# Third mask added by the vector engine, scan decays in a PSUM bank, first norm scaled on ACT, group norm centred by TensorE

**Profiler page.** How to read it: one execution, slowest core, us unless ns; L and a number is a source line. 1 busy time by engine, 2 the same in 40 slices (tenths; PEclk the granted TensorE clock), 3 DMA queues, 4 the chain that set the end, 5 groups by cost and what they waited for, 6 DMA issues and landing times.

```text
span 1670.5 us, 49107 instructions
## 1 busy us (share of the span) xinstructions
PE 1495.8 (90%) x21688; PEld 1145.4 (69%) x21688; DVE 1030.6 (62%) x1865; ACT 660.4 (40%) x1395; POOL 658.3 (39%) x604
## 2 busy tenths in 40 slices
PE   6877999898999999899999989999998989987665
PEld 4655777676777777677777767677776767765443
DVE  1255665776666576665767576666657766663732
ACT  2323444524443452444444343444445344432221
POOL 1043524435252443525253352535245352523510
PEclk9889999999999999999999999999999999997888
DMA  7030412204041230403132140403113040401300
GB/s 281 11 49 19 62 22 37 55 18 75 21 62 21 37 57 15 76 21 62 21 49 47 20 69 21 75 21 61 23 30 60 20 75 21 52 9 20 46 7 8
DMA packets 74403, 73.35 MB, mean 44 GB/s; under 512 B 28496, under 2 KB 63440, under 8 KB 73808
## 3 DMA queue, kind: packets, MB, share of 16 engines
q1 hardware_dynamic: 74192, 70.23, 22.6%
HBM read 32.45 MB, written 4.19 MB: 22 GB/s over the span
## 4 chain that ended last, share of the span: by engine, by line
PE 72%; DVE 12%; ACT 7%; issue 5%; POOL 2%; DMA 0%; POOLq 0%; DVEq 0%; ACTq 0%
PE pw L398 24%; PE pw L376 12%; PE pw L598 7%; PE pw L382 6%; PE pw L592 5%; PE pw L542 3%; DVE mx L1088 3%; PE pw L505 3%; PE pw L387 2%; ACT ptA L825 2%; DVE ab L1238 2%; PE pw L535 2%; PE pw L712 2%; ACT qz L849 2%; DVE a L1179 1%
## 5 line engine op out<-in xcount | busy, mean ns | idle before, releaser
L1238 DVE TENSOR_TENSOR_SCAN ab<-wS,ab 128x260 f32<-128x260 f32 x256 | 256.9, 1054 | 23.9 <-ACT ab L936 23.5
L1052 POOL TENSOR_TENSOR ab<-ab,kvrg 128x512 f32<-128x512 f32 x128 | 161.1, 1259 | 178.8 <-DVE ab L1238 178.8
L1018 POOL TENSOR_TENSOR ab<-big,kvrg 128x512 f32<-128x512 f32 x128 | 184.2, 1439 | 23.0 <-DMA big<-kvrg 23.0
L1088 DVE TENSOR_REDUCE mx<-pw 128x16 f32<-128x1024 f32 (+1 forms) x128 | 150.1, 1213 | 38.6 <-PE pw L398 37.2
L1041 POOL TENSOR_TENSOR big<-big,xaB 128x512 f32<-128x512 f32 x80 | 92.8, 1177 | 139.6 <-DVE big L1217 139.6
L592 PE MATMUL pw<-tA,wb 128*128 128x256 f32 x512 | 126.9, 398 | 0.7 <-DVE tA L1183 0.7
L376 PE MATMUL pw<-big,wb 128*128 128x256 f32 x512 | 126.1, 390 | 0.2 <-ACT kvrg L906 0.2
L1003 POOL TENSOR_TENSOR vtmp_A<-mv_A,eps 128x2 f32<-128x2 f32 x16 | 3.1, 195 | 308.9 <-DVE mv_A L1108 308.9
L598 PE MATMUL pw<-wb,ptA 128*128 128x256 f32 x512 | 118.3, 385 | 0.0
L592 PEld LDWEIGHTS pw<-tA,wb 128*128 128x128 f32 x512 | 96.4, 196 | 29.1 <-issue 15.2
L376 PEld LDWEIGHTS pw<-big,wb 128*128 128x128 f32 x512 | 94.4, 192 | 18.6 <-issue 5.7
(11 more groups left out here) (219 smaller groups left out, 3154.8 us busy)
## 6 DMA issues: line engine op xcount, KB each, us to landing
big<-kvrg SPq DMA_DIRECT2D x256, 128.0 KB, 3.9
hT<-in_h SPq DMA_DIRECT2D x16, 512.0 KB, 4.9
wb<-in_wb SPq DMA_DIRECT2D x1, 5056.0 KB, 23.5
a<-in_x SPq DMA_DIRECT2D x16, 256.0 KB, 2.8
xB<-in_x SPq DMA_DIRECT2D x16, 256.0 KB, 2.8
m<-in_amask SPq DMA_DIRECT2D x64, 64.0 KB, 2.1
result<-c SPq DMA_DIRECT2D x16, 256.0 KB, 2.1
m<-in_mask SPq DMA_DIRECT2D x16, 128.0 KB, 2.7
```

The source lines that it names most:

```text
L1018: G.tensor_tensor(ab[i % 4][:, :, :, 1:S + 1], vx[i % 3].rearrange("p j (b s) -> p j b s", b=NB), k, ALU.mult).then_inc(a_ok, 1)
L1052: G.tensor_tensor(ab[i % 4][:, :, :, 0:S], st[i % 2][:, :, :, 0:S], r, ALU.mult).then_inc(pd_ok, 1)
L1088: V.tensor_reduce(mx[:, 2 * j:2 * j + 2, g * p:g * p + g], pw[:, 2 * j:2 * j + 2, :].rearrange("p r (g s) -> p r g s", g=g), AXX, ALU.max) ...
L1238: last = V.tensor_tensor_scan(st[i % 2][:, j, :, :].rearrange("p b s -> p (b s)"), wS[:, i // 4, :, :].rearrange("p b s -> p (b s)"), ab[i ...
```

**Old kernel.**

- time, median of 3 runs: 1676.07 us (1666.13 to 1682.43)
- profiled execution, time and span: 1672.4 us, 1670.5 us
- mean granted TensorE clock: 0.967 of full speed
- PE busy: 1495.8 us (90%)
- DVE busy: 1030.6 us (62%)
- ACT busy: 660.4 us (40%)
- POOL busy: 658.3 us (39%)
- chain of waits, by engine: PE 72%, DVE 12%, ACT 7%, issue 5%
- 200 to 776 us (six stretches of 96 us): busy per 96 us: PE 90.67, DVE 63.56, ACT 41.00, POOL 40.37

**Computes.**

```python
# stage B: decaying state, then a norm over the 8 channels of each head
w = jnp.exp(-jnp.exp(time_decay + jnp.tanh(xw @ td_w1) @ td_w2)).reshape(b, l, h, s_)
def step(s, rkvw):
    r_t, k_t, v_t, w_t = rkvw
    a = k_t[..., :, None] * v_t[..., None, :]
    out = jnp.einsum('bhi,bhij->bhj', r_t, u * a + s)
    s = a + w_t[..., :, None] * s
    return (s, out)
m = og.mean(-1, keepdims=True)
va = ((og - m) ** 2).mean(-1, keepdims=True)
og = ((og - m) / jnp.sqrt(va + 1e-05)).reshape(b, l, e) * gn_w + gn_b
...
# stage C: the last attention
scores = jnp.einsum('bkgld,bksd->bkgls', q, k) * scale
scores = scores + encoder_attention_mask[:, :, None, :, :]
attn = jax.nn.softmax(scores, axis=-1)
```

**Change tried.** The maxima of the last attention: TensorE no longer adds the mask; the vector engine adds it while it copies the scores from the banks to SBUF, and reduces them there; the mask is loaded a second time with queries on the partitions. The decays are written by one ACT instruction into bank 5, shifted by one position, and the scans read them from the bank, 256 elements in place of 260; both halves of the sums then share bank 4. GpSimd makes its products two scans ahead. The division of the first norm is ACT's for both token halves. The transposes ahead of the group norm become products with a matrix that also subtracts the mean of each head, so the vector engine no longer computes and subtracts it. The two products of a mixing pair alternate. The terms of the first token are formed from the bank. The order of the steps is another one.

```diff
-GN = 3 + 2 + 2 + 3 * NEWTON
+KV_DVE = ()
+KV_AHEAD = 2
+GN = 2 + 2 + 3 * NEWTON
...
-ORDER = "AABACBABCBCCBBABCCBACBBCBBBBBBCBBACBACCBAACBACAACABBBCAABBCBBCABABBBBBCACCABCCACBB"
+ORDER = "AABACBABCCBCABCABCABBCBBCABBAABABACBACBCBCBBCCBBACBAABBCABABACBBCBBBCBBBACCBACCBCB"
...
                     sp.dma_start(m3[32 * g:32 * g + 32, :, :, :], amask_d[bass.ds(t * NB, NB), :, :].rearrange("b (h x) k -> x b h k", h=2)).then_inc(ld_3, 16)
+                for e in range(2):
+                    sp.dma_start(m3q[S * e:S * e + S, :, :], amask_d[bass.ds(t * NB, NB), :, :].rearrange("b q k -> q b k")).then_inc(ld_3, 16)
 
             def load_x(t, to, which):
                 sp.dma_start(to[:, :, :], x_d[:, bass.ds(t * TT, TT), :]).then_inc(which, 16)
...
                                      kT[group(r), k, b, :], i + k == 0, False)
                     else:
                         for r in range(4):
-                            into(ps[r][:, 256 * i:256 * i + 256], q3T[group(r), b, :, :].rearrange("p k s -> p (k s)"),
-                                 kz3[group(r), b, :, :], i == 0, False)
-                for i in range(2):
-                    b = 2 * p + i
-                    if layer == 0:
+                            last = into(ps[r][:, 256 * i:256 * i + 256], q3T[group(r), b, :, :].rearrange("p k s -> p (k s)"),
+                                 kz3[group(r), b, :, :], i == 0, i == 1)
+                if layer == 0:
+                    for i in range(2):
+                        b = 2 * p + i
                         for r in range(4):
                             last = into(ps[r][:, 256 * i:256 * i + 256].rearrange("p (k s) -> p k s", k=2)[:, :, 0:S], w("top")[group(r), :],
                                         m0[group(r), b, :].unsqueeze(1).broadcast_to([32, 2, S]), False, i == 1)
-                    else:
-                        for g in range(4):
-                            for r in range(4):
-                                last = into(ps[r][group(g), 256 * i:256 * i + 256].rearrange("p (v s) -> p v s", v=4), w("eye")[group(r), :],
-                                            m3[group(r), b, g % 2, :].unsqueeze(1).broadcast_to([32, 4, S]), False, i == 1)
                 last.then_inc(a_ps, 1)
 
...
-                out = (b4, b5)[m]
+                out = kn(b4)[:, m, :]
...
-            def mix(j):
-
-                f = MIX[j]
-                g = group(f % 4)
+            def mixes(*js):
+
                 for m in range(2):
-                    last = mm(kn((b4, b5)[j % 2])[:, m, :], w("m2", f // 4)[g, m * P:(m + 1) * P], thB[g, f // 4, :], start=True, stop=True)
-                last.then_inc(m2_ps, 1)
+                    for j in js:
+                        f = MIX[j]
+                        g = group(f % 4)
+                        last = mm(kn((b4, b5)[j % 2])[:, m, :], w("m2", f // 4)[g, m * P:(m + 1) * P], thB[g, f // 4, :], start=True, stop=True)
+                        if m == 1:
+                            last.then_inc(m2_ps, 1)
+
...
                     pe.wait_ge(ruk_ok, t + 1)
-                    pe.wait_ge(e1_ok, t + 1)
+                    pe.wait_ge(pk_sb, t * 6 + 6)
                     for m in range(2):
-                        last = mm(kn(b5)[:, m, :], w("blk", m), ruk[:, m, :], start=True, stop=True)
+                        last = mm(kn(b4)[:, m, :], w("blk", m), ruk[:, m, :], start=True, stop=True)
                     last.then_inc(cb_ps, 1)
                 elif name == "sum":
                     if i == 0:
-                        pe.wait_ge(pk_sb, t * 6 + 6)
+                        pe.wait_ge(cv_ok, t + 1)
                     if i == 2:
-                        pe.wait_ge(cv_ok, t + 1)
+                        pe.wait_ge(ot_sb, t * 2 + 1)
                     gather(t, i)
-                elif name == "oturn":
-                    pe.wait_ge(ot_sb, t * 2 + i + 1)
-                    for c in range(TT):
-                        last = nc.tensor.transpose(kn(b4)[:, c, i * P:(i + 1) * P], oT[:, i, tok(c)], ident)
-                    if i == 1:
-                        last.then_inc(ot_ps, 1)
+                elif name == "oturn" and i == 1:
+                    pe.wait_ge(sc_ok, t * 8 + 8)
+                    for m in range(2):
+                        pe.wait_ge(ot_sb, t * 2 + m + 1)
+                        for c in range(TT):
+                            last = mm(kn(b5)[:, c, m * P:(m + 1) * P], oT[:, m, tok(c)], w("centre"), start=True, stop=True)
+                    last.then_inc(ot_ps, 1)
...
-                        pe.wait_ge(a_mx, 4 * a + 2)
+                        pe.wait_ge(a_rd, t * 4 + 2)
...
                     act.wait_ge(rs_b["A"], t * 2 + 1)
-                    A(a2[:, 1, :], a1[:, 1, :], ACT.Copy, scale=rstd["A"][:, 1:2]).then_inc(n0_act, 1)
+                    for c in range(TT):
+                        last = A(a2[:, c, :], a1[:, c, :], ACT.Copy, scale=rstd["A"][:, c:c + 1])
+                    last.then_inc(n0_act, 1)
...
-                    act.wait_ge(m2_mx, t * 5 + 5)
                     for k in range(2):
-                        last = A(sxB[:, k, :, :], seqs(kn(b5)[:, k, :]), ACT.Exp, bias=vec("td", k))
+                        last = A(late[:, k, :, 1:S], seqs(kn(b5)[:, k, :])[:, :, 0:S - 1], ACT.Exp, bias=vec("td", k))
                     last.then_inc(e1_ok, 1)
                     act.wait_ge(e1_ok, t + 1)
-                    for k in range(2):
-                        last = A(wS[:, k, :, 1:S + 1], sxB[:, k, :, :], ACT.Exp, scale=-1.0)
-                    last.then_inc(pk_sb, 1)
+                    A(b5[:, :], late[:, :, :, :].rearrange("p k b s -> p (k b s)"), ACT.Exp, scale=-1.0).then_inc(pk_sb, 1)
...
-                    act.wait_ge(gn_d, t * GN + 3)
-                    A(flat(b3), flat(b2), ACT.Square).then_inc(gn_p, 1)
+                    act.wait_ge(ot_ps, t + 1)
+                    A(flat(b3), b5[:, :], ACT.Square).then_inc(gn_p, 1)
...
-                k = kS[:, i // 4, :].rearrange("p (b s) -> p b s", b=NB).unsqueeze(1).broadcast_to([P, 2, NB, S])
-                G.tensor_tensor(ab[i % 4][:, :, :, 1:S + 1], vx[i % 3].rearrange("p j (b s) -> p j b s", b=NB), k, ALU.mult).then_inc(a_ok, 1)
+                k = kS[:, i // 4, :].rearrange("p (b s) -> p b s", b=NB)[:, :, 0:S - 1].unsqueeze(1).broadcast_to([P, 2, NB, S - 1])
+                G.tensor_tensor(ab[i % 4][:, :, :, 1:S], vx[i % 3].rearrange("p j (b s) -> p j b s", b=NB)[:, :, :, 0:S - 1], k, ALU.mult).then_inc(kv_pool, 1)
...
-                    outer(t, 0)
+                    for j in range(KV_AHEAD):
+                        if j not in KV_DVE:
+                            outer(t, j)
                 elif name == "scan":
-                    if i + 1 < 8:
-                        outer(t, i + 1)
+                    if i + KV_AHEAD < 8 and i + KV_AHEAD not in KV_DVE:
+                        outer(t, i + KV_AHEAD)
...
-            def maxima(layer, a, p):
+            def maxima(layer, a, p, t):
                 g = 4 if layer == 0 else 8
                 dve.wait_ge(a_ps, 2 * a + p + 1)
+                src = pw[:, 0:4, :]
+                if layer == 1:
+
+                    src = pt[1][p]
+                    if p == 0:
+                        dve.wait_ge(m3_ok, t + 1)
+                    for i in range(2):
+                        at = slice(256 * i, 256 * i + 256)
+                        V.tensor_tensor(src[:, :, at].rearrange("p r (v s) -> p r v s", v=4), pw[:, 0:4, at].rearrange("p r (v s) -> p r v s", v=4),
+                                        m3q[:, 2 * p + i, :].unsqueeze(1).unsqueeze(1).broadcast_to([P, 4, 4, S]), ALU.add).then_inc(a_rd, 1)
+                    dve.wait_ge(a_rd, t * 4 + 2 * p + 2)
                 for j in range(2):
                     V.tensor_reduce(mx[:, 2 * j:2 * j + 2, g * p:g * p + g],
-                                    pw[:, 2 * j:2 * j + 2, :].rearrange("p r (g s) -> p r g s", g=g), AXX, ALU.max).then_inc(a_mx, 1)
+                                    src[:, 2 * j:2 * j + 2, :].rearrange("p r (g s) -> p r g s", g=g), AXX, ALU.max).then_inc(a_mx, 1)
...
-            def mixed_first(to, m, t):
-                v = to.rearrange("p k (b s) -> p k b s", b=NB)[:, :, :, 0]
-                return V.tensor_tensor(v, v, first[:, m, :, t * NB:(t + 1) * NB], ALU.add)
+            def mixed_first(to, m, k, src, t):
+
+                return V.scalar_tensor_tensor(to[:, k, :].rearrange("p (b s) -> p b s", b=NB)[:, :, 0], seqs(src)[:, :, 0], aff[:, m, 1, k:k + 1],
...
-                    dve.wait_ge(rs_b["A"], t * 2 + 1)
-                    V.tensor_scalar(a2[:, 0, :], a1[:, 0, :], rstd["A"][:, 0:1], None, ALU.mult).then_inc(hz_ok, 1)
...
-                                                    wS[:, i // 4, :, :].rearrange("p b s -> p (b s)"),
+                                                    kn(b5)[:, i // 4, :],
...
-                elif name == "gnorm" and i == 0:
```

(101 more changed lines are left out.)

3 lines of the change are left out of this document (1 added, 2 removed).

**After the run.** The edit saved 2.6% of the run time.

The changed kernel takes 1628.98 us (median of 4 runs, 1625.36 to 1632.48), the kernel before 1671.53 us beside it (1666.13 to 1682.43): a ratio of 0.9737, 95% interval 0.9678 to 0.9797. The profiled span fell from 1670.5 to 1626.5 us.

The account below looks back on a forecast made before the run. The prediction took TensorE to bound the kernel, busy 90% of the span. From 1676 us it took 38 us of work and 40 us of waits, and added 10 us of new waits: 1608 us, range 1562 to 1668.

Parts of the forecast that it names:

- work term: TensorE's own work: mask products of the last maxima lost, centring products gained, net 38 us less.
- 51 us of mask products: On TensorE, at the last maxima: the mask products go, taking 51.1 us of busy time away.
- 13 us of centring products: On TensorE: 64 transposes of 12.9 us become 128 f32 product instructions, some 13 us more.
- three waits of 74 us: TensorE's waits of 27.2, 25.9 and 21.1 us, on steps the new order moves apart; 40 us expected to go.
- its 10 us: New TensorE waits at the last maxima's transpose and the sums, from additions falling among the scans: about 10 us.
- 1054 ns: On the vector engine: each scan taken at 1054 ns, with the additions falling among the scans.
- way to the other side: Additions wholly on the chain from maxima to transpose, 77 us, old waits returning elsewhere: 1715 us; slower by over 1%: 0.10.

**Why the prediction was right, and where it was off.**

The forecast of 1608 us (1562 to 1668) held the measured 1629 us, and the way was right: TensorE bounds the kernel, and in the new order less work for it made the kernel faster; in the old order it did not. That the time came out inside the range is therefore in part luck: it hangs on a part of the change that the forecast gave no worth: the short scans.

**The main cause.** TensorE has 36.3 us less busy time, most of it from the mask products of the last maxima, and the new order together with the short scans keeps this from being given back in waits. With those products put back on TensorE and everything else as changed, the kernel took 1658.1 us, 29 us more. The other parts together, without the mask move, were worth 19 us (0.9893 of the kernel before, 0.9854 to 0.9931). Neither the order nor the short scans could be spared: with the decays back in SBUF the changed kernel took 1711 us, and with the old order of steps 1727 us, both slower than the kernel before.

**The work term came out right, by two sizes that offset each other.** Forecast: 51 us of mask products away, 13 us of centring products added, 38 us less in all; TensorE's busy time fell by 36.3. Putting the mask products back in place of the additions raised TensorE's busy time by 43.8 us, not 51 (1459.5 to 1503.3), and the time by only 29 us, because idle time shrank by 14.0 us. The centring costs 8.8 us in its row, not 13. The row of the mixing products is 6.1 us lower, which was not counted; whether the alternating or the order did that was not separated.

**The mis-sized term is the waits.** The forecast took 40 us away from three waits of 74 us (on the first norm, on the first attention's exponentials, on the last maxima) and let 10 come back, 30 us less; TensorE's idle time fell by 7.7 us. The three waits went further down than forecast, by 61 us, to 12.8. But others came up: on GpSimd's products after the scans, from 3.8 to 23.9 us, and on ACT around the key and query products of the last attention (steps k3, x3turn and q3, of which the last two now follow each other), from 2.8 to 31.2 us. The forecast expected its 10 us at the maxima's transpose and at the sums, and waits did come at both; but it put them down to the additions, and these cost nothing: with the mask left out of the maxima the kernel took 1629.1 us, the same, and TensorE still waited 23.6 us on GpSimd's products.

**What the forecast left out is the scan.** It carried the scans over at 1054 ns. With the decays in a bank they take 671 ns, and with nothing but the decays back in SBUF they took 1109 ns and the changed kernel 1711 us, 82 us more. So with scans as long as the forecast had them, the kernel is about as slow as in the forecast's own way to the other side. The reason is argued from the order and its waits: the new order gathers the scans in a stretch in which TensorE has less of other stages to do, and TensorE's wait on the products after the scans was 55.6 us with the decays in SBUF against 23.9. The new order alone, in the kernel before, took 1756 us, 5% slower, and had the same wait at 55.8 us.

**The way to the other side was real.** The forecast priced it at 1715 us: the additions standing wholly on the chain from the maxima to their transpose. The mask move alone, in the old order, took 1747 us, 4.5% slower than before. There the vector engine was busy 14.93 of 15 us and TensorE 9.51; TensorE's idle time in the whole run rose by 58.5 us and its busy time, at a lower granted clock (0.923 against 0.967), by 14.9. The wait was not at the transpose of the maxima itself (4.9 us) but just ahead of it, on outputs of stage B that the vector engine forms after the additions (39.0 us), and on the first norm (47.2 us where it was 27.2). The whole change with the old order took 1727 us. In the new order the same additions lie beside 17.67 us of TensorE's work in 18 us.

So the parts don't add up: the mask move alone costs 74 us and the new order alone 83 (1747.4 and 1755.9 us against 1673.0), and together with the decays in a bank and the smaller parts they gain 43. What each of the smaller parts (first norm on ACT, centring by TensorE, GpSimd two scans ahead, alternating mixing products) brings by itself was not tried.

**What to carry to other kernels.**

When work is moved from the engine that bounds a kernel to one with room, look at the stretch where it will stand, not at the share of the span: the receiving engine was 62% busy on average, and with the moved work it had no gap there for 13 us. Then give the bounding engine something else to do between the moved work and what waits for it; here the same move was a loss of 74 us in the old order with long scans and a gain of 29 us in the new order with short ones. And where a vector instruction reads two operands from SBUF beside GpSimd, look at the spread of its durations before taking its mean for its price: a shortest time far below the mean is room to be had. The kernel before showed it already: 666 ns the shortest scan, 699 the median, 1708 the longest, for a mean of 1054.

**What the runs showed of the hardware.**

The scans' length depends on where their operands lie and on what GpSimd does meanwhile. With both in SBUF, beside GpSimd's products, they spread widely, as the instructions of the scan's line show (ns min/median/max), first in the changed kernel with the decays in SBUF:

```profile
L1263 DVE TENSOR_TENSOR_SCAN ab<-wS,ab x256: 656/692/1775, 122.7 to 1612.2; 128x256 f32<-128x256 f32 x128
```

then with one of them in a bank:

```profile
L1262 DVE TENSOR_TENSOR_SCAN ab<-pw,ab x256: 659/664/692, 119.0 to 1529.3; 128x256 f32<-128x256 f32 x128
```

The shortest are alike; with the bank no scan is longer than 692 ns, and GpSimd's products shorten from 1437 to 1259 ns. Counted in the traces: with both operands in SBUF, the 59 scans with no GpSimd instruction beside them took 682 ns at most, the 197 others 1242 ns on average; with one operand in a bank, the 219 scans beside a GpSimd instruction took 671 ns on average, as did the 37 others. So it isn't the bank that makes a scan fast: the two engines held each other up, and one operand in a bank ended it. The Trainium skill, page "SBUF — State Buffer", section "Who interferes with whom", says that a vector instruction with two SBUF inputs contends with a GpSimd instruction that reads SBUF. The two lines above agree.

Where TensorE waits more, its granted clock is lower as well. In the mask move alone its granted clock was 0.77 of full speed, a mix of the levels of 2.4 and 1.2 GHz, in the 15 us in which it was busy for 9.51, against 1.00 (2.4 GHz) where it was busy 17.67 of 18 us; over the whole run 0.923 against 0.967 in the kernel before. Its busy time rose to 1510.7 us from 1495.8, although the mask products were gone. Counted in the two traces, 213 us of its busy time lay at 1.2 GHz, against 84 us in the kernel before. The median product of the MLP took 634 ns at 1.2 GHz and 379 ns at 2.4 GHz in this run, so by an estimate from these numbers the lower clock cost about 50 us, as much as the mask products' row had held.
